# Reordering a decoder layer's router, scatters and first routed tiles

## The diff under test

Three moves. The logits of chunks 0 to 2 go behind the four `down` steps of chunk 0 on TensorE, and their copy out of the accumulators goes further down on the vector engine. Up to four scatters are under way at a time, where there were two. On the vector engine the turns of the first two routed tiles stand ahead of the gate multiplication of `up` (3, 1); on the scalar engine the first two weight copies stand ahead of the `silu` of `up` (3, 1), and wait for the lowering of chunk 2, not for its addition.

```diff
+SCATTERS = 4
...
-        scattered = [sem(f"scattered{p}") for p in range(2)]
+        scattered = [sem(f"scattered{p}") for p in range(SCATTERS)]
...
             weigh_values(3)
-            route_logits(range(NC - 1))
             for j in range(CB):
                 down(0, j)
+            route_logits(range(NC - 1))
             up(1, 0)
             up(1, 1)
             t.wait_ge(logits_put, 1)
...
             turn_x3(2)
-            put_logits(0, range(NC - 1))
             add_shared(0, 0)
             add_cross(3)
...
             add_shared(0, 3)
+            put_logits(0, range(NC - 1))
             for f in range(3):
                 gate_up(1, f)
...
             gate_up(NC - 1, 0)
             add_shared(2, CB - 1)
-            gate_up(NC - 1, 1)
-
-
-            v.wait_ge(experts_known, 1)
             put_x(0)
             put_x(1)
+            gate_up(NC - 1, 1)
+
+
             gate_routed(0)
             put_x(2)
...
-            for f in range(AHEAD):
-                silu_up(NC - 1, f)
+            silu_up(NC - 1, 0)
...
-            a.wait_ge(shared_added, CB * (NC - 1))
-            for n in range(3):
-                copy_weights(n)
-                if n:
-                    act_routed(n - 1)
+            a.wait_ge(down_made, CB * (NC - 1))
+            copy_weights(0)
+            copy_weights(1)
+            silu_up(NC - 1, 1)
+            act_routed(0)
+            copy_weights(2)
+            act_routed(1)
...
-                    if n >= 2:
-                        g.wait_ge(scattered[n % 2], 16 * (n // 2))
+                    if n >= SCATTERS:
+                        g.wait_ge(scattered[n % SCATTERS], 16 * (n // SCATTERS))
                     if n == NB:
-                        G.mark(g.tensor_scalar(XN[:, 0:NB - 1, D:W], XN[:, 0:NB - 1, D:W], 1.0, None, ALU.add))
+                        done = NB - SCATTERS + 1
+                        G.mark(g.tensor_scalar(XN[:, 0:done, D:W], XN[:, 0:done, D:W], 1.0, None, ALU.add))
                         G.settle()
-                    if n == NB + 1:
-                        G.mark(g.tensor_scalar(XN[:, NB - 1, D:W], XN[:, NB - 1, D:W], 1.0, None, ALU.add))
-                    if n == 2 * NB - 1:
+                    if NB < n < NB + SCATTERS:
+                        last = n - SCATTERS
+                        G.mark(g.tensor_scalar(XN[:, last, D:W], XN[:, last, D:W], 1.0, None, ALU.add))
+                    if n == 2 * NB - SCATTERS + 1:
                         G.settle()
                     g.indirect_dma_start(
                         out=x_slots, out_offset=bass.IndirectOffsetOnAxis(ap=slot_i[:, i, b:b + 1].bitcast(U32), axis=0),
-                        in_=XN[:, b, :], in_offset=None).then_inc(scattered[b % 2], 16)
+                        in_=XN[:, b, :], in_offset=None).then_inc(scattered[n % SCATTERS], 16)
...
-            for p in range(2):
-                q.wait_ge(scattered[p], 16 * NB)
+            for p in range(SCATTERS):
+                q.wait_ge(scattered[p], 16 * 2 * NB // SCATTERS)
```

## What the kernel has to compute

```python
def _swiglu(x, w1, w2, w3):
    return jax.nn.silu(x @ w1) * (x @ w2) @ w3
shared_out = jnp.sum(jax.vmap(lambda w1, w2, w3: _swiglu(x, w1, w2, w3))(shared_w1, shared_w2, shared_w3), axis=0)
scores = jax.nn.sigmoid(x @ router_w)
sel_scores = scores + expert_bias
_, top_idx = jax.lax.top_k(sel_scores, K)
top_scores = jnp.take_along_axis(scores, top_idx, axis=-1)
gates = jnp.sum(jax.nn.one_hot(top_idx, E, dtype=scores.dtype) * top_scores[..., None], axis=-2)
...
def body(acc, ws):
    w1, w2, w3, g = ws
    return (acc + _swiglu(xf, w1, w2, w3) * g[:, None], None)
routed_out, _ = jax.lax.scan(body, jnp.zeros_like(xf), (routed_w1, routed_w2, routed_w3, gf))
return shared_out + routed_out.reshape(x.shape)
...
x = x + _L0_ffn_ref(_layernorm(x, axis=-1), ...)
```

## The kernel as it stood

| what | value |
|---|---|
| time, median of 3 runs | 533.02 us (532.75 to 534.55) |
| the profiled execution: its time / its span | 535.37 us / 534.1 us |
| TensorE matmul, busy share of the span | 96% |
| VectorE / ScalarE / GpSimd, busy share | 62% / 45% / 41% |
| granted clock, 252.0 to 258.6 us | 1.00 |
| granted clock, 258.6 to 263.3 us | 0.74 |
| granted clock, 263.3 to 277.8 us | 0.97 |
| granted clock, 366.8 to 380.0 us | 1.00 |
| first of the 32 scatters, start | 312.11 us |
| TensorE waiting for the turn `xT` (L1166) | 2.1 us, once |
| TensorE waiting for the turn `xt` (L1270) | 1.6 us, once |

### Its profile

One profiled execution on the slowest core, in us unless ns is written; L12 is line 12 of the kernel. 1 busy time (PEld: TensorE's weight loads), 2 busy tenths in 40 slices (PEclk: granted clock), 3 DMA queues, 4 the chain that ended last, 5 costly groups with the idle time before them and its releaser, 6 DMA issues.

```text
span 534.1 us, 10603 instructions
## 1 busy us (share of the span) xinstructions
PE 512.5 (96%) x3706; PEld 356.5 (67%) x3706; DVE 329.1 (62%) x717; ACT 241.8 (45%) x376; POOL 220.1 (41%) x428
## 2 busy tenths in 40 slices
PE   8988899999999999999899999998999999999998
PEld 7554455445655657655574476466999999999557
DVE  6878887899998996995443752212444444443285
ACT  8346665666656657545304100101655555554110
POOL 2445787677545645503020044662233333333200
PEclk9999998999999999999899999999999999999999
DMA  7894373555341409983079516224643434331472
GB/s 236 246 239 151 114 220 98 174 145 161 112 143 34 162 13 112 275 202 95 11 251 348 188 43 215 89 84 86 110 101 100 102 98 105 95 99 51 144 288 80
DMA packets 92612, 75.05 MB, mean 141 GB/s; under 512 B 49968, under 2 KB 85936, under 8 KB 90768
## 3 DMA queue, kind: packets, MB, share of 16 engines
q1 hardware_dynamic: 88576, 63.19, 45.1%
q0 software_dynamic: 3792, 10.39, 5.3%
q10 hardware_dynamic: 192, 0.79, 0.7%
HBM read 46.87 MB, written 27.08 MB: 138 GB/s over the span
## 4 chain that ended last, share of the span: by engine, by line
PE 70%; DVE 14%; issue 5%; SPq 4%; ACT 3%; DMA 2%; POOL 1%; DVEq 0%; POOLq 0%; ACTq 0%
PE ps L747 17%; PE ps L808 16%; PE ps L760 10%; PE ps L819 8%; PE ps L522 3%; DVE nmax L1002 2%; PE ps L453 2%; SPq L1941 2%; PE ps L510 2%; PE ps L649 2%; PE ps L624 2%; PE ps L489 2%; DVE OT L1009 2%; SPq L1949 1%; DMA pack_q<-qk_parts 1%
## 5 line engine op out<-in xcount | busy, mean ns | idle before, releaser
L808 PEld LDWEIGHTS ps<-xt,Wn 128*128 128x128 f32 x752 | 91.0, 192 | 4.9 <-issue 2.6
L808 PE MATMUL ps<-xt,Wn 128*128 128x128 f32 x752 | 91.5, 275 | 1.7 <-DVE xt L1270 1.6
L1002 DVE TENSOR_REDUCE nmax<-ps 128x8 f32<-128x1024 f32 x64 | 77.4, 1214 | 17.3 <-PE ps L489 16.4
L1786 POOL DMA_INDIRECT y_rows<-yo,goes_to x47 | 45.7, 972 | 77.2 <-DVE yo L1286 76.8
L1507 ACT ACTIVATE prob<-ps 128x1024 f32<-128x1024 f32 x64 | 65.3, 1021 | 26.7 <-PE ps L510 26.5
L1604 ACT ACTIVATE sil<-ps 128x512 f32<-128x512 f32 x32 | 19.1, 597 | 115.9 <-PE ps L747 115.8
L1278 DVE TENSOR_TENSOR ht<-sa,ps 128x256 f32<-128x256 f32 x47 | 19.7, 420 | 73.5 <-PE ps L819 70.1
L747 PE MATMUL ps<-xT,W2s 128*128 128x512 f32 x128 | 60.4, 594 | 0.2 <-DVE hTs L1201 0.2
L747 PE MATMUL ps<-xT,W1s 128*128 128x512 f32 x124 | 58.7, 595 | 0.7 <-ACT sil L1604 0.6
L760 PE MATMUL ps<-W3s,hTs 128*128 128x256 f32 x256 | 56.5, 381 | 0.0
L1891 POOL DMA_INDIRECT x_slots<-XN,slot_i x32 | 31.8, 993 | 58.6 <-DVE slot_i L1251 38.0
(11 more groups left out here) (193 smaller groups left out, 790.9 us busy)
## 6 DMA issues: line engine op xcount, KB each, us to landing
W<-in_L_ffn_routed_w_dram SPq DMA_DIRECT2D x16, 512.0 KB, 8.9
pack_q<-qk_parts SPq DMA_DIRECT2D x48, 128.0 KB, 3.2
xg<-x_slots SPq DMA_DIRECT2D x92, 64.0 KB, 2.2
x_slots<-zero SPq DMA_DIRECT2D x11, 512.0 KB, 11.6
qk_parts<-part SPq DMA_DIRECT2D x21, 256.0 KB, 3.0
pack_k<-qk_parts SPq DMA_DIRECT2D x42, 128.0 KB, 3.1
W<-in_L_ffn_routed_w_dram SPq DMA_DIRECT2D x4, 1024.0 KB, 9.1
yg<-y_rows SPq DMA_DIRECT2D x4, 1024.0 KB, 8.8
```

The source lines that it names most:

```text
L808: r = t.matmul(ps[:, 2 + p, h * P:(h + 1) * P], Wn[:, n % 3, k, h * P:(h + 1) * P], xt[:, p, k, :], start=(k == 0), stop=(k == KT - 1))
L1002: v.tensor_reduce(nmax[:, s % 4, a, :, :], ps[:, b:b + 2, :].rearrange("p m (h t) -> p m h t", h=4), AX_X, ALU.max, negate=True).then_inc( ...
L1786: g.indirect_dma_start(out=y_rows, out_offset=bass.IndirectOffsetOnAxis(ap=goes_to[:, n:n + 1].bitcast(U32), axis=0), in_=yo[:, p, :], in_ ...
```

## Measured

Run time went down by 0.84%.

The changed kernel took 529.33 us (median of 12, 527.45 to 532.47) beside 533.60 us for the kernel before (median of 12, 531.66 to 537.75). The ratio is 0.9916, with a 95% interval of 0.9892 to 0.9939: 4.5 us faster (3.3 to 5.8). Two executions of the kernel before, at 652 and 1796 us, lie far outside all others and are left out of every comparison.

A forecast was written before the change was run, and what follows sets the result against it. TensorE was taken to bound the kernel around the change, idle in two places only: 533.0 - 3.6 (router's wait and clock) - 1.5 (first routed tile) = 527.9 us, range 526.9 to 529.7 us.

The forecast's parts named there:

- the size of the clock's share: At the router and first shared lowering: clock 0.74 from 258.6 to 263.3 us against 1.00, counted within the 3.6 us saved.
- the need for quicker scatters: Before the first routed tile: scatters must end sooner, 1.27 us apart instead of some 1.67, for the 1.5 us gain.
- The router's wait of 2.12 us goes: Behind the last cross-attention matmuls: the shared lowering starts at once instead of TensorE waiting 2.12 us for the vector engine's turn.
- The wait also takes the clock: Behind the router's wait: the clock is lowered too; at full clock the 19.10 us stretch saves 3.6 us, wait included.
- TensorE's wait for the turn of the first routed tile goes: At the routed stage's start: earlier turn and weight copies remove a 1.57 us wait if the tile is there; counted 1.5 us.
- This needs the scatters to end sooner: Before the first routed tile: the stage begins 3.6 us sooner, so without closer scatters the time is 529.4 us.
- the second term: At the first routed tile: the 1.5 us saved by turning it and copying its weights earlier.
- Four scatters might hinder one another: At the scatters: 2.0 us apart, first turn about 5.8 us later, time near 538.8 us; chance of any slower result 0.02.
- The routed stage moves up as a whole: Behind the first routed tile: the routed stage is TensorE's chain, so all of it starts earlier by the time saved.

## Looking back

### Why the prediction was right, and where it missed

The main cause of the 4.5 us is that TensorE, the engine that sets this kernel's time, lost two waits: 2.1 us for the router's operand and 1.6 us for the first routed tile. Both parts were run alone. With only the router's logits moved behind the first shared lowering the kernel took 531.44 us beside 533.04, by the ratio 2.0 us faster (0.4 to 3.5); with everything but that move it was 1.7 us faster than before (0.3 to 3.0). In the trace of the first, TensorE has no wait left at the router and still 1.39 us at the first tile; in the trace of the second it is the other way round.

The prediction was 527.9 us, between 526.9 and 529.7; 529.33 was measured, near the upper end. Two of its steps missed, the size of the clock's share and the need for quicker scatters; the other steps held. Step by step:

- *The router's wait of 2.12 us goes, because the lowering needs nothing of the turn.* Right: the lowering, the shared expert's last product that now stands ahead of the router, starts at once, and the logits, copied later, made nobody wait.
- *The wait also takes the clock, together 3.6 us.* The mechanism is right, its size holds in part of the executions only. In the traces the stretch from the last cross-attention matmuls to the next shared `up` step shrank from 20.99 to 17.06 us, 1.64 of these 3.93 us the clock: the router's matmuls 2.61 to 1.43 us, the lowering 14.37 to 13.91. That it was the clock is shown by the kernel before with 16 useless transposes put into the wait: in its trace the granted clock stayed at 1.00 and the stretch took 19.36 us, though the router still waited for the same turn. But 13 of 31 timed executions of the kernel before had a mean granted clock of 1.000, so no such drop. A saving of 1.64 us in at most 18 of 31 is at most 0.95 us on average, where I counted some 1.5 always: that term was too large. The Trainium skill ("TensorE: Matmul & The Clock Gate", section "Part 1: The HAM clock gate (the "warmup" mystery)") names the two levels, 1.2 and 2.4 GHz, and says that how many of one kernel's first matmuls meet the lower one changes from run to run. The traces agree on the levels, with a granted 0.50 in the low stretches and 1.00 beside them; that a drop in the middle of the kernel also comes in part of the runs is shown here by the mean clocks.
- *TensorE's wait for the turn of the first routed tile goes: 1.5 us.* Right: 1.73 us in the traces, from the last `up` matmuls to the first matmuls of the routed tile (the raise).
- *This needs the scatters to end sooner; if they get no closer, the second term goes and the time is 529.4 us.* This step failed, at least in part. With two scatters under way instead of four, and all else as in the changed kernel, the time was 529.00 us, the ratio 0.9916, the same as with four, and in the trace the raise started only 0.06 us later. I took the old turn's place, 6.5 us behind the last scatter, as fixed; but there the turn also stood behind the gate multiplication, and with the new order it came 6.1 us behind the last scatter. The rest was luck of the traced execution: its scatters took 51.3 us from first to last, against 52.5 in the trace I read. With the scatters of the other traces with two under way I estimate that 0.3 to 1.4 us of the gain would be lost, and at the same mean clock the executions with two took 1.0 us more than those with four; so the term is not gone with two scatters, and how much of it four save on average stays open. The reverse is clear: four scatters with the old order of the first tiles left a wait of 1.39 us, although the tile's fetch had begun some 14 us ahead of the turn. The new order is needed for the gain; of the 8.1 us by which four scatters bring the fetch forward, most is a reserve.
- *Four scatters might hinder one another and run 2.0 us apart.* They did not: the last was issued 43.2 us after the first (307.97 to 351.15), 1.39 us apart, against 52.5 us before (1.69 apart by the rows, where I wrote 1.67).
- *The routed stage moves up as a whole.* Right: 162.3 us from the first raise to the end in both traces.

The sum with the terms as measured in the traces: 2.3 us for the router's wait with its join, 1.7 for the first tile, and 0 to 0.95 for the clock, is 4.0 to 5.0 us; 4.5 was measured. At a mean clock of 1.000, where no drop counts, the kernel before took 532.48 us (median of 13) and the changed kernel with two scatters 528.68 (median of 6, timed beside them): 3.8 us, about the two waits alone. The router's move alone gave 2.0 us (0.4 to 3.5) where 2.3 to 3.3 would be expected by this; that agrees, but too loosely to say how many executions pay for the clock. All three traces with the router's wait unfilled also have the drop, so the share of executions without it is known from the mean clocks only and stays open.

### What to carry to other kernels

Where one engine is busy 96% of the time, look for its few brackets with a wait and ask of each what the next work in line really needs; work that needs less can go first, and that alone moved the end here. A wait can cost more than its length through the clock of what follows, but look at the clock of many executions before the extra is counted in full. Before making a producer faster, look for what else its consumer stands behind: here quicker scatters gained nothing (a wait of 1.39 us stayed) until the order was changed. And do not read from one trace that a producer is in time: with two scatters it was just in time in the one execution traced, and in other traces two at a time took up to 1.3 us longer.

### What the runs showed of the hardware

In the kernel before, TensorE was idle for 2.1 us ahead of the router at a granted 1.00, and the drop to 0.50 came only when it was at work again. So it was in all three traces with this wait (the kernel before twice, and the changed kernel with the router put back in front), 0.1 to 0.7 us after the work came back (with the router in front it was back at 259.96 us, and the mean clock of the microsecond from 260 us was 0.82, of the next 0.50). The useful work paid 1.64 us for it, beside the 2.12 us of the wait.

The attention stage has another such place, around 86 to 92 us, behind a wait for a fetch. There the clock fell to 0.50 in five of the eight traces, behind waits of 0.79 to 1.32 us, and not in the other three, behind waits of 0.34, 0.74 and 0.90 us. The wait's length alone does not decide it, as 0.79 us had a drop and 0.90 us had none. With such drops and with fetches that come earlier or later, the end of the attention stage differs by up to 3 us between traces (the last cross-attention matmuls start at 254.53 to 257.61 us), more than either half of this change is worth; the traces' stretches told more here than the times.

The spacing of the scatters: with two under way the 32 indirect DMAs were issued 1.65 to 1.69 us apart on average (five traces), with four 1.37 to 1.40 us apart (three traces).
